# Pairing the row maxima on VectorE and moving two padding steps in three small attentions

### Which function is being tuned?

```python
# layer 0
q = apply_axial_rope((x @ Wq).reshape(b, n, 32, 8), pos_map)
k = apply_axial_rope(k.reshape(b, ctx_n, 32, 8), ctx_pos_map)
logits = einsum('bqhd,bkhd->bhqk', q, k) * scale
w = softmax(logits, axis=-1)
attn = einsum('bhqk,bkhd->bqhd', w, v)
x = x + tanh(g_xattn[0]) * (attn.reshape(b, n, 256) @ Wout + bout)
# layer 1, inside the feed-forward part
scores = where(causal, einsum('bqhd,bkhd->bhqk', q, k) / sqrt(HD), min)
mod = 0.1 * tanh((einsum('bhqk,bkhd->bqhd', softmax(scores), v).reshape(b, s, d) @ Wo.T) @ A)
# layer 3
ctx = attn(ln(q), ln(k_main), v_main) + attn(ln(q), ln(k_dca), v_dca)
x = x + tanh(g_xattn[3]) * (ctx @ Wo + bo)
```

### What does the change do?

With both numbers of slots, VectorE now handles the two maxima of a pair together in the even slot, and nothing in the odd one. `pad_max` stands one slot sooner (NS - 2 for NS - 1). With 32 heads `pads` stands three slots later (-7 for -10), so in slot 1 of the period before the batch's scores instead of slot 6 of the period before that one. The maxima keep their semaphore, which each of them still raises by one.

```diff
-            OFF = dict(turn=-4, value=-1, score=0, pad_max=NS - 1, turn_max=NS, score_t=NS + 1, av=NS + 3)
+            OFF = dict(turn=-4, value=-1, score=0, pad_max=NS - 2, turn_max=NS, score_t=NS + 1, av=NS + 3)
...
-                OFF.update(copy_x=-16, project=-13, heads=-12, pads=-10, turn_av=2 * NS + 2, attended=2 * NS + 2,
+                OFF.update(copy_x=-16, project=-13, heads=-12, pads=-7, turn_av=2 * NS + 2, attended=2 * NS + 2,
...
                     def score(b, u, r):
                         ch = chain[0]
-                        j, half = u % PER, u // PER
-                        dve.wait_ge(s_ps.sem, s_ps.at(b, u + 1))
-                        S = PS[u % 2][:, :].rearrange("p (h c) -> p h c", h=4)
-                        for a, (lo, hi) in enumerate(segs):
-                            first = PER * 4 * half + j
-                            dst = nmax[:, a, first:first + 3 * PER + 1:PER]
-                            ins = dve.tensor_reduce(dst, S[:, :, lo:hi], AX, ALU.max, negate=True)
-                            if a < len(segs) - 1:
-                                ch.step(ins)
-                        ins.then_inc(s_max.sem, 1)
+                        if u % 2:
+                            return
+                        for n in (u, u + 1):
+                            j, half = n % PER, n // PER
+                            dve.wait_ge(s_ps.sem, s_ps.at(b, n + 1))
+                            S = PS[n % 2][:, :].rearrange("p (h c) -> p h c", h=4)
+                            for a, (lo, hi) in enumerate(segs):
+                                first = PER * 4 * half + j
+                                dst = nmax[:, a, first:first + 3 * PER + 1:PER]
+                                ins = dve.tensor_reduce(dst, S[:, :, lo:hi], AX, ALU.max, negate=True)
+                                if a < len(segs) - 1:
+                                    ch.step(ins)
+                            ins.then_inc(s_max.sem, 1)
```

### What did one profiled run look like?

The page is one execution under the profiler, slowest core; times in us unless marked ns, Lnnn a source line. Parts: engine busy times, 40 slices in busy tenths (PEclk is TensorE's granted clock), DMA queues, the critical chain, the costliest instruction groups (busy, mean ns, idle before and its releaser), DMA issues. The chain is left out here.

```text
span 3119.7 us, 46833 instructions
## 1 busy us (share of the span) xinstructions
PE 2629.6 (84%) x16070; PEld 1981.0 (64%) x16079; DVE 1604.7 (51%) x3874; ACT 1110.0 (36%) x1917; POOL 627.8 (20%) x530
## 2 busy tenths in 40 slices
PE   5889945499999769989799999996986888689998
PEld 3656623287787646658666666665874666576657
DVE  5554456432232454446555555555566887442227
ACT  2543312234434224432155555454212444212211
POOL 1000000011111100012133333333214432250004
PEclk7876656699999979999899999999996888699999
DMA  1000020200000100000100000000000000331112
GB/s 72 5 4 3 2 94 12 87 4 4 0 3 0 54 1 2 0 5 1 70 3 2 2 2 2 3 0 29 1 1 6 4 5 2 149 117 43 45 37 80
DMA packets 33217, 74.34 MB, mean 24 GB/s; under 512 B 8433, under 2 KB 26481, under 8 KB 29890
## 3 DMA queue, kind: packets, MB, share of 16 engines
q1 hardware_dynamic: 30018, 64.26, 5.7%
q0 software_dynamic: 3072, 8.39, 0.9%
HBM read 56.12 MB, written 16.52 MB: 23 GB/s over the span
## 5 line engine op out<-in xcount | busy, mean ns | idle before, releaser
L924 DVE TENSOR_REDUCE nmax<-PS 128x4 f32<-128x512 f32 (+1 forms) x320 | 176.8, 579 | 187.1 <-PE PS L684 178.8
L1249 PE MATMUL PS<-WO,QT 128*128 128x256 f32 x1024 | 240.1, 379 | 0.0
L1128 POOL TENSOR_TENSOR PR<-PR,STAT 128x512 f32<-128x512 f32 x128 | 133.3, 1041 | 510.4 <-DVE STAT L1321 510.4
L1310 DVE TENSOR_REDUCE STAT<-PS 128x4 f32<-128x512 f32 x128 | 88.4, 691 | 284.1 <-PE PS L1216 284.1
L1249 PEld LDWEIGHTS PS<-WO,QT 128*128 128x128 f32 x1024 | 190.3, 190 | 23.5
L1026 ACT ACTIVATE pT<-PS 128x512 f32<-128x512 f32 x256 | 149.5, 599 | 116.7 <-PE PS L707 116.1
L1122 POOL TENSOR_TENSOR STAT<-STAT,MHALF 128x4 f32<-128x4 f32 x128 | 129.0, 1008 | 274.3 <-DVE STAT L1296 273.5
L1394 ACT ACTIVATE PR<-PR 128x512 f32<-128x512 f32 x128 | 80.6, 630 | 231.8 <-DVE PR L1313 231.8
L1216 PEld LDWEIGHTS PS<-KT,QT 128*128 128x128 f32 x1024 | 129.3, 191 | 39.2 <-issue 38.4
L1295 DVE TENSOR_REDUCE STAT<-QT 128x4 f32<-128x512 f32 x128 | 87.5, 683 | 129.2 <-ACT QT L1357 129.2
L375 PE MATMUL PS<-IDENT,xn 128*128 128x128 f32 x224 | 38.4, 352 | 130.8 <-DVE xn L322 71.6
(11 more groups left out here) (319 smaller groups left out, 6199.5 us busy)
## 6 DMA issues: line engine op xcount, KB each, us to landing
EXP_routed<-experts SPq DMA_DIRECT2D x8, 1536.0 KB, 11.7
WREG<-weights SPq DMA_DIRECT2D x4, 1536.0 KB, 8.0
rows_in<-ZERO SPq DMA_DIRECT2D x1, 4992.0 KB, 16.2
XG_routed<-rows_in SPq DMA_DIRECT2D x39, 128.0 KB, 2.0
rows_out<-Y_routed SPq DMA_DIRECT2D x39, 128.0 KB, 1.7
WREG<-weights SPq DMA_DIRECT2D x2, 2129.0 KB, 10.5
WREG<-weights SPq DMA_DIRECT2D x2, 2048.5 KB, 9.9
WO<-wo SPq DMA_DIRECT2D x2, 2048.0 KB, 7.6
```

The costliest lines, as they stand in the source:

```text
L924: ins = dve.tensor_reduce(dst, S[:, :, lo:hi], AX, ALU.max, negate=True)
L1128: pool.tensor_tensor(pr, pr, psums[:, t % 2, :].unsqueeze(2).broadcast_to([P, 4, P]), ALU.mult).then_inc(p_norm.sem, 1)
L1249: ins = pe.matmul(PS[5][:, 0:DIM], OTS[:, t % 2, c * P:(c + 1) * P], wo[:, 4 * part + c, :], start=(part == 0 and c == 0), stop=(part == 3 ...
```

### What were the times without the change?

| what | us |
|---|---|
| median of three runs | 3124.6 (3123.19 to 3126.05) |
| the profiled execution | 3121.42, its span 3119.7 |
| TensorE busy (matmul) | 2629.6 (84%) |
| VectorE busy | 1604.7 (51%) |
| ScalarE busy | 1110.0 (36%) |
| GpSimd busy | 627.8 (20%) |

### Faster or slower?

Change in run time: -2.6%.

The changed kernel took 3035.0 us against 3123.9 us (medians of four runs each), a ratio of 0.974 with a 95% interval of 0.968 to 0.980: 89 us less. The profiled executions differ by as much, 3119.7 and 3030.8 us of span. One of the four runs after took 3064.8 us and the other three 3032.7 to 3037.2 us; its mean granted clock over the whole run was 0.902, that of the other three 0.912 to 0.915.

The account below looks back on a forecast made before the run. In the 32-head and two-segment attentions TensorE was taken to stand still for VectorE's fixed order, and its clock to fall after idle time. Terms of 15 + 18 + 17 = 50 us off 3124.6 gave 3075 us, range 3035 to 3110.

Parts of the forecast that it names:

- Waits taken away in the 32-head attention, put at 15 us: First attention (32 heads): of 17.2 us that TensorE waits for maxima and residual add, 15 us come back.
- The clock, put at a third of 50 us: Slow batches, 180 to 260 us and the next 80: shorter idle time wins back a third of some 50 us, 17.
- The two-segment attention, put at 18 us of waits: Two-segment attention: of 29.7 us of TensorE waits 18 come back, before VectorE, busy 69.23 of 80 us, becomes the limit.
- The causal attention, put at nothing: Causal attention: it waits mostly for ScalarE's copies and gains nothing, give or take 2 us.
- The rival, that moved gaps would bring the low clock into batches that had run at full clock: Batches at 100 to 180 us and causal attention: 50 us lost against 33 regained, about 3142 us; slower 0.06.

### Why the prediction came out as it did

The outcome was faster, as forecast with 50 us, but by 89 us, at the very edge of the range that was given (3035 to 3110); that 3035.0 still lies in it is luck. The main cause is TensorE's clock in the 32-head attention: its mean rose from 0.69 to 0.86, and 54 to 65 of the 89 us come from that. The step that failed is the size of that term, put at 17 us.

- **Waits taken away in the 32-head attention, put at 15 us: about right.** TensorE's idle time there fell by 10 us, from 36.9 to 26.9. That is less than the change is worth at full clock, since in the kernel before the waits for VectorE were hidden in most slow batches: three batches that ran at full clock in both kernels took 18.1 us each before and 16.7 after, 1.4 us less, which makes 21 us over 15 batches. Which waits went was only partly foreseen. Those for the padded maxima (8.6 us) and for the second maximum of a pair (3.7 us) went but for one of 1.0 us. The one for the residual add stayed (4.9 us before, 6.9 after): the padding of the maxima now stands ahead of the add and delays it instead.
- **The clock, put at a third of 50 us: right in kind, far too small.** That attention ended 74.7 us sooner, which leaves 54 us for the clock beside the 21 above, or 65 beside the 10. Its mean clock was 0.99 from 91 to 289 us, where before the longest such stretch went from 116 to 180 us. Two runs carry the cause. With six useless matmuls per batch put into the wait of the kernel before, nothing else changed, the time fell to 3073.1 us and the stage's clock rose to 0.85. With 1.4 us of idle per batch put back into the changed kernel, the time rose to 3162.6 us and the clock fell to 0.60. The prediction priced a slow stretch rightly (534 matmuls in 80 us where full clock needs 54) and then went wrong twice. It counted two stretches of 80 us, some 50 us of loss, where the whole stage had lost 99 by the same reckoning (2748 matmuls, which at 199 in 20 us need 276 us, took 375). And it counted on a third of that with nothing in the trace to say a third; more than half of the 99 came back.
- **The Trainium skill on this.** The Trainium skill, "TensorE: Matmul & The Clock Gate", section "What's actually happening", says that the throttled state is the default and that activity releases it. The run with useless matmuls agrees: more work, 50 us less time, and a stage clock of 0.85 for 0.69. The same page, section "A second HAM failure mode: psum-queue depth-cycling", tells of a kernel whose clock swings because TensorE idles briefly and often between groups. The trace agrees in kind: gaps of 0.7 and 1.2 us in batches of 24.5 us went with 232 us at the low level.
- **The two-segment attention, put at 18 us of waits: 11 us measured, and not from waits.** TensorE's wait for the padded maxima did go, from 26.7 to 2.3 us, but the turn of q and k, which had waited 6.2 us for the pads, now waits 29.2, since each pad now comes behind maxima that were moved ahead of it. TensorE's idle time in that attention was 51.9 us before and 53.3 after. What fell is its busy time, by 12.4 us for the same matmuls, at a mean clock of 0.85 for 0.81. The prediction had named VectorE as the limit (it was busy 87% of 80 us inside that stage) and left it too much room; a clock term for this attention it did not have.
- **The causal attention, put at nothing: right.** It runs at nearly full clock before and after (0.98 and 0.99 over 227 us that hold most of it), and took 228.2 and 227.6 us from its first turn of q to its last product with the values.
- **The rival, that moved gaps would bring the low clock into batches that had run at full clock:** it did not happen, but it was not idle talk. With the pairing and the earlier padding alone and the pads at their old slot, one gap of up to 3.2 us opened ahead of the value product, the clock went to 0.64, and the kernel took 3131.8 us against 3122.8. The move of the pads alone took 3047.4 us: it carries nearly the whole gain in the 32-head attention, and the pairing pays only in the two-segment one. That attention took 305.8 to 308.8 us in the three kernels profiled without the pairing and 297.8 to 302.8 in the three with it, so what it is worth is 3 to 11 us. The two parts don't add up to the whole (75 us less and 9 us more against 89 us less), since the pairing does harm in the first attention while the pads stand behind it.

What stays open: how much idle time, and how spread, this clock bears. In the kernel before, batches with gaps of the same kind ran at full clock from 116 to 180 us and others didn't. And these gaps are not the only thing that it falls behind: in the changed kernel it fell once more near 291 us, right behind a wait of 0.7 us for ScalarE that was there in every version, and stayed low for most of what was left of the stage (a mean of 0.59 from 291.7 to 347 us). The runs of one and the same kernel differ by their clock too: the four of the changed kernel had a mean clock of 0.912 to 0.915 at 3032.7 to 3037.2 us and 0.902 at 3064.8, and the ten of the kernel before went from 0.894 at 3104.6 us down to 0.872 at 3158.3. Why one run is granted more than another, nothing here shows.

### What carries over to other kernels?

Where TensorE's mean clock in a stage lies between its two levels, price a gap of TensorE by what the clock does behind it: multiply the stage's time by its mean clock, and what is missing to the time is what closing the gaps may give back at most. Here that is 116 of 375 us, of which 54 to 65 came. It is an upper bound and too high, since eight score products take 1.11 us at the low level and 0.66 at the full one: 1.7 times as long, not twice. A cheap test before reordering anything is to fill the suspected gap with matmuls of no use; if the time falls, the gap is worth closing properly. And put what another engine needs next (here the padded maxima and the add) ahead of what has slots to spare (here the pads), but where the engine in the middle is busy for some 85% of the time, expect the wait to move rather than to go.

### What was unexpected in the hardware?

A wait of 1.4 us per batch, 21.5 us in all, made a stage 125 us longer, some 103 of them beyond its own length, by the clock, and 96 extra matmuls made a kernel 50 us faster. The stage's time multiplied by its mean clock hardly moved, whatever the order of the work: 259, 258, 265, 253 and 255 us for the kernel before, the full change, the pads alone, all but the pads, and the idle time put back; only the one with extra matmuls differs, with 281 us. So in this stage the differences in time between five kernels were for the most part differences in granted clock. That the product stays so nearly the same is in part chance: slow batches cost fewer clock cycles than fast ones (1.11 us at half rate against 0.66 at full), and this offsets the waits taken away.
